# Two-layer graph attention on eight cores: score, outputs and scaling interleaved within a pair of key tiles

## The chip, the cores and the metric

One Trainium2 chip; the kernel runs on all 8 of its cores, each with its own element of the batch. The metric is the device time in microseconds of the slowest core.

## What is computed

The input `x` is 8 x 2048 x 256, `adj` a 2048 x 2048 matrix of zeros and ones. Layer 0 is multi-head attention (4 heads of 64) in which the keys are cut into chunks of 256 and the softmax is taken within a chunk; layer 1 is a graph attention layer with one head. The part that matters here:

```
scores = einsum('bhnd,bhjcd->bhnjc', q, kc) / sqrt(Dh)
scores = clip(scores, -10, 10)
scores = where(mask == 0, -10, scores)
attn   = softmax(scores, axis=-1)          # over the 256 keys of a chunk
ctx    = einsum('bhnjc,bhjcd->bhnd', attn, vc)
out    = layernorm(ctx @ Wo.T + bo + x) * gamma + beta
x      = layernorm(x + out)
```

Since each chunk has a softmax of its own, the outputs of every chunk are divided by their own sums before they are added up over the chunks.

## The kernel before

The queries are cut into 4 blocks of 512. Within a block, the first layer walks over 32 steps: two pairs of heads, and for each the 16 key tiles of 128 keys. Two steps, which are the two tiles of one chunk for one pair of heads, make a *pair* `p`; a block has 16 pairs, the layer 64 (`p` from 0 to 63). `attend` on each engine runs over *slots* `u` = 0 to 15 of block `n`; slot `p = 16 n + u`. The engines run their own instruction lists in order, and semaphores written out by hand tie them together:

- TensorE, `score(n, s)` (line 1341): six matmuls write the scores of one step, keys by queries, for both heads, into one half of the PSUM tile `S`. There are two halves, so the score of step `t` waits until VectorE has clipped step `t-2`.
- VectorE, `clip(n, s)` (line 871): one instruction on 128 x 1024 takes the scores through both limits and the mask into `probs`. It waits for its score.
- ScalarE, `exps` (line 642): the exponential, in place.
- GpSimd, `rest` (line 477): for 12 of every 16 key tiles (all but 1, 5, 9 and 15) what the upper 16 bits of a probability leave over, into `prest`.
- TensorE, `pv(v)` (lines 1368 to 1372): outputs of one head for both tiles of a pair, `LAG` = 2 slots behind the scores. `v = 2p` is the first head of pair `p`, `v = 2p + 1` the second. A split tile takes 12 short matmuls, one that isn't split 4 in full precision, recorded as 8. The first head's outputs go to bank 0 of `R` in even pairs and to bank 2 in odd ones; the second head's always go to bank 1.
- VectorE, `recip(p)` (line 879) and `scale(p)` (lines 898, 900, 903): the outputs of pair `p` are multiplied by the reciprocals of their sums. Even pairs take one multiplication (line 898). Odd pairs take a multiplication in PSUM (line 900) and an addition to the even pair's result (line 903).
- GpSimd, `accumulate` (line 471): adds the scaled outputs up.

Because bank 1 serves every pair, `pv` has the wait `o_scaled >= v // 2 - 1 + x` (x is 0 for the first head, 1 for the second): the second head's outputs of pair `p` wait for the scaling of pair `p-1`, the first head's for that of pair `p-2`.

In slot `p`, TensorE issues `score(2u)`, `score(2u+1)`, `pv(2(p-2))`, `pv(2(p-2)+1)`, and after them what else belongs to the slot: transposes of the adjacency matrix for the next block (line 1287), of the context (1392) and of the finished rows (1419), and the output projection (1295). VectorE issues `recip(p-3)`, `scale(p-3)`, some work of the residual and the layer norm (`dve_mix_pre`), `clip(2u)`, more such work (`dve_mix_mid`, and `mix_rest`, line 940, in slot 13), `clip(2u+1)`, and again such work (`dve_mix_post`). In the first block, `bo_place` (lines 966, 968) stands at the end of slot 3.

Of the kernel before, what the change touches and what calls it, by code (L numbers as in the profile page):

```python
# [34 lines left out]
def adj_resnorm_kernel(nc, x, adj, Wq, bq, Wk, bk, Wv, bv, Wo, bo, gamma, beta, W1, a1, out):  # L35
# [25 lines left out]
    LAG = 2  # L61
# [9 lines left out]
    with ExitStack() as ctx:  # L71
# [159 lines left out]
        def blk(n):  # L231

            return bass.ts(n, BLK)
# [68 lines left out]
        def tile(t):  # L302

            return t % MT
# [9 lines left out]
        def pair_banks(p):  # L314

            return R[:, p % 2:p % 2 + 2, :]
# [487 lines left out]
        def _(dve):  # L804
# [58 lines left out]
            def clip(n, s):  # L863

                t = n * STEPS + s
                dve.wait_ge(scored, t + 1)
                if n > 0 and s in (0, CH):
                    dve.wait_ge(lim_made, n * 2 * NT + (NT if s == 0 else 2 * NT))
                if n == 0 and s < MT and s % KT == 0:
                    dve.wait_ge(lim_made, s // KT + 1)  # L870
                dve.scalar_tensor_tensor(probs[:, t % SLOTS, :, :], S[:, t % 2, :, :], -CLIP,  # L871
                                         limit[:, tile(t), blk(n)].unsqueeze(1).to_broadcast([P, 2, BLK]),
                                         ALU.max, ALU.min).then_inc(clipped, 1)

            def recip(p):

                sums = pair_banks(p)[:, :, 0:NT * DV].rearrange("p b (t d) -> p b t d", t=NT)[:, :, :, DH]
                dve.wait_ge(pv_done, 2 * p + 2 + AHEAD)
                dve.reciprocal(rz[:, p % 2, :, :], sums).then_inc(rz_made, 1)

            def scale(p):


                n, g = p // (2 * CH), p // CH % 2
                dve.wait_ge(rz_made, p + 1)
                if p == 2:
                    dve.wait_ge(v_split, NB + AHEAD)
                into_ctx = p % CH < 2
                dst = ctxs[:, :, g * P:(g + 1) * P] if into_ctx else osb[:, p // 2 % OSB, :, :]
                dst = dst.rearrange("p t (b d) -> p b t d", b=2)  # L890
                o = pair_banks(p)[:, :, 0:NT * DV].rearrange("p b (t d) -> p b t d", t=NT)[:, :, :, 0:DH]
                by_sums = rz[:, p % 2, :, :].unsqueeze(3).to_broadcast([P, 2, NT, DH])
                if p % 2 == 0:
                    if not into_ctx:
                        dve.wait_ge(summed, adds(p - 2) + AHEAD)
                    elif n > 0:
                        dve.wait_ge(cT_psum, n * 2 - 1 + g + AHEAD)
                    dve.tensor_tensor(dst, o, by_sums, ALU.mult).then_inc(o_scaled, 1)  # L898
                else:
                    dve.tensor_tensor(o, o, by_sums, ALU.mult).then_inc(o_inplace, 1)  # L900
                    dve.wait_ge(o_inplace, p // 2 + 1)
                    dve.wait_ge(o_scaled, p)
                    dve.tensor_tensor(dst, o, dst, ALU.add).then_inc(o_scaled, 1)  # L903
# [110 lines left out]
            def attend(n, first):  # L1014

                for u in range(SLOT):
                    p = n * SLOT + u
                    if p > LAG:
                        recip(p - LAG - 1)
                        scale(p - LAG - 1)  # L1020
                    if n > 1 and u == 0:
                        shifts(1, n - 2)
                    if not first and u in dve_mix_pre:
                        dve_mix_pre[u](n - 1)
                    clip(n, 2 * u)
                    if n > 1 and u in (2, 3):
                        x1T_rest(n - 2, u - 2)
                    if not first and u in dve_mix_mid:
                        dve_mix_mid[u](n - 1)
                    if u == 13:  # L1030
                        mix_rest(n, 0)
                    clip(n, 2 * u + 1)
                    if first and u < 2:
                        v_value_in(NB - 2 + u)
                    if first and u == 3:
                        bo_place()
                    if first and u in dve_w1:
                        dve_w1[u]()
                    if not first and u in dve_mix_post:
                        dve_mix_post[u](n - 1)  # L1040
# [214 lines left out]
        def _(pe):  # L1255
# [73 lines left out]
            def score(n, s, no_wait=False):  # L1329

                t = n * STEPS + s
                m, o = tile(t), t % STEPS // MT
                if n == 0 and o == 0 and m % NT == 0:
                    pe.wait_ge(k_split, m // NT + 1 + AHEAD)
                if not no_wait:
                    pe.wait_ge(clipped, t - 1)
                passes = ((0, 0), (1, 0), (0, 1))
                for kk, qk in passes:
                    for e in range(2):
                        rows_e = slice(e * DH, (e + 1) * DH)  # L1340
                        last = pe.matmul(S[:, t % 2, e, :], lhsT=K[rows_e, kk, o, m * P:(m + 1) * P],  # L1341
                                         rhs=Q[rows_e, n, qk * FT + o, :],
                                         start=(kk, qk) == passes[0], stop=(kk, qk) == passes[-1])
                last.then_inc(scored, 1)

            def pv(v):

                j, x = v % MT // 2, v % 2
                h = v % STEPS // MT * 2 + sub_head(v)
                made = v - x + 2  # L1350
                if v < MT and v % NT == 0:
                    pe.wait_ge(v_split, v // NT + 1 + AHEAD)
                if v == 2:
                    pe.wait_ge(lim_made, NT + 1)
                if x == 0:
                    pe.wait_ge(exped, made)
                    pe.wait_ge(pool_rest_made, rests(made - 1))
                if v > 2:
                    pe.wait_ge(o_scaled, v // 2 - 1 + x)
                for q in range(NT):  # L1360
                    cols = slice(q * P, (q + 1) * P)
                    for i in range(KT):
                        m, slot = j * KT + i, (v - x + i) % SLOTS
                        o = R[:, bank(v), q * DV:(q + 1) * DV]
                        e = sub_head(v)
                        if m in SPLIT_TILES:
                            hi, rest = pbf[:, slot, e, cols], prest[:, slot, e, cols]
                            pe.matmul(o, lhsT=hi, rhs=Vp[:, m, 0, h, :], start=i == 0, stop=False)  # L1368
                            pe.matmul(o[:, 0:DH], lhsT=hi, rhs=Vp[:, m, 1, h, 0:DH], start=False, stop=False)  # L1369
                            last = pe.matmul(o, lhsT=rest, rhs=Vp[:, m, 0, h, :], start=False, stop=i == KT - 1)  # L1370
                        else:
                            last = pe.matmul(o, lhsT=probs[:, slot, e, cols], rhs=V[:, m, h * DV:(h + 1) * DV],  # L1372
                                             start=i == 0, stop=i == KT - 1)
                last.then_inc(pv_done, 1)
# [51 lines left out]
            def attend(n, first):  # L1426


                adj = FIRST_ADJ if first else ADJ
                for u in range(SLOT):  # L1430
                    p = n * SLOT + u
                    score(n, 2 * u, no_wait=p == 0)
                    if first and u == 0:
                        pe.wait_ge(k_split, NB + AHEAD)
                    score(n, 2 * u + 1, no_wait=p == 0)
                    if first and u < 2:
                        v(NB - 2 + u)
                    if first and u in FIRST_LIMITS:
                        for i in FIRST_LIMITS[u]:
                            transpose_adj(0, i)  # L1440
                    if first and u == LAG:
                        pe.wait_ge(v_made, NB + AHEAD)
                        pe.wait_ge(v_ones, 2)
                    if p >= LAG:
                        pv(2 * (p - LAG))
                        pv(2 * (p - LAG) + 1)
                    if n > 1 and u in (1, 2):
                        x1T(n - 2, u - 1)
                    if not first and u in pe_mix:
                        pe_mix[u](n - 1)  # L1450
                    if n < NB - 1 and u in adj:
                        transpose_adj(n + 1, adj.index(u))
                    if u == 12:
                        mix_T(n, 0)
# [172 lines left out]
```

## Time and profile before

| | us |
|---|---|
| median of 3 runs (lowest to highest) | 493.68 (492.42 to 493.74) |
| the profiled execution's own time | 491.72 |
| its span, slowest of the cores | 489.9 |
| TensorE busy (modelled) | 437.5 |
| VectorE busy | 401.1 |
| GpSimd busy | 350.2 |
| ScalarE busy | 317.5 |

The first layer's slots 3 to 63 take the stretch from 60.53 to 321.20 us. The profile has one page of sums for the slowest core, and views that are asked of the trace: busy time of each engine by stretch, the waits, and the instructions in order of time. A matmul's recorded end is modelled and includes its way through the array, so lengths on TensorE are best read from start to start.

### The profile page before, as it was taken

The page shows a single profiled execution, that of the slowest core. Times are in us where ns is not written, and L with a number is a line of the kernel's source. Part 1 is how long each engine was busy: PE and PEld are TensorE (multiplying, and loading weights), DVE is VectorE, ACT ScalarE, POOL GpSimd, SP SyncE. Part 2 cuts the span into 40 slices and gives each one's busy share as a digit, 9 for nine tenths or more (in the row PEclk, how much of TensorE's full clock was granted, in tenths as well). Part 3 has the DMA queues.
Part 4 walks back from the last instruction along what each step waited for, and adds up shares of the span by engine and source line. Part 5 has one row for each costly group of instructions (what it writes and reads, how often), then busy time and mean ns, then how long its engine had stood idle before and what let it go on. Part 6 is the DMA issues. An engine that isn't in the chain of part 4 may idle for free.

```text
span 489.9 us, 12324 instructions; the slowest of 8 cores (487.1 to 489.9 us)
## 1 busy us (share of the span) xinstructions
PE 437.5 (89%) x5211; PEld 317.8 (65%) x5211; DVE 401.1 (82%) x712; ACT 317.5 (65%) x405; POOL 350.2 (71%) x299
## 2 busy tenths in 40 slices
PE   4998999999999989999899999888549999999992
PEld 3564766777776757776667767576317776676781
DVE  2546799999989898999999999979888799784734
ACT  2345867868548868659677557455346867969770
POOL 1342869888898899898897898879734465564661
PEclk9999999999999999999999999999667999999998
DMA  6999501560001034112211010000100000100102
GB/s 170 171 133 138 79 2 22 111 88 1 3 2 44 3 44 88 23 27 42 26 21 44 1 46 1 1 28 17 44 0 1 2 1 1 44 1 0 45 1 86
DMA packets 17238, 19.66 MB, mean 40 GB/s; under 512 B 1312, under 2 KB 15648, under 8 KB 17184
## 3 DMA queue, kind: packets, MB, share of 16 engines
q0 software_dynamic: 7488, 8.39, 12.4%
q1 hardware_dynamic: 9696, 10.49, 7.8%
q8 instruction: 41, 0.67, 0.6%
q14 instruction: 13, 0.11, 0.1%
HBM read 23.07 MB, written 2.10 MB: 51 GB/s over the span
## 4 chain that ended last, share of the span: by engine, by line
PE 48%; DVE 27%; ACT 9%; POOL 8%; issue 5%; DMA 1%; POOLq 0%; ACTq 0%; DVEq 0%
PE R L1372 9%; PE S L1341 9%; DVE probs L871 9%; PE S L1295 5%; POOL prest L477 5%; PE R L1295 4%; DVE R L1055 3%; PE S L1491 3%; PE S L1490 3%; PE S L1492 3%; PE R L1368 3%; ACT probs L642 3%; DVE st L907 2%; PE R L1369 2%; PE R L1469 2%
## 5 line engine op out<-in xcount | busy, mean ns | idle before, releaser
L477 POOL TENSOR_TENSOR prest<-probs 128x1024 f16<-128x1024 f32 x96 | 182.7, 1917 | 40.4 <-ACT probs L642 40.0
L642 ACT ACTIVATE probs<-probs,lift 128x1024 f32<-128x1024 f32 x128 | 145.5, 1148 | 80.6 <-DVE probs L871 80.2
L871 DVE SCALAR_TENSOR_TENSOR probs<-S,limit 128x1024 f32<-128x1024 f32 x128 | 151.2, 1213 | 2.1 <-PE S L1341 1.8
L1341 PE MATMUL S<-Q,K 64*128 64x512 f16 x768 | 96.4, 378 | 10.0 <-DVE probs L871 8.8
L1368 PE MATMUL R<-V,probs 128*128 128x65 f16 x768 | 100.7, 194 | 4.1 <-DVE osb L898 1.6
L1368 PEld LDWEIGHTS R<-V,probs 128*128 128x128 bf16 x768 | 83.6, 113 | 29.9 <-issue 18.2
L1369 PE MATMUL R<-V,probs 128*128 128x64 f16 x768 | 100.6, 194 | 0.0
L1370 PE MATMUL R<-V,prest 128*128 128x65 f16 x768 | 99.4, 192 | 0.0
L1372 PE MATMUL R<-V,probs 128*128 128x65 f32 x512 | 89.7, 288 | 0.0
L1372 PEld LDWEIGHTS R<-V,probs 128*128 128x128 f32 x512 | 76.7, 190 | 0.0
L248 POOL TENSOR_TENSOR prest<-probs 128x1024 f16<-128x1024 f32 x24 | 45.4, 1893 | 39.0 <-ACT probs L750 39.0
L1370 PEld LDWEIGHTS R<-V,prest 128*128 128x128 f16 x768 | 72.4, 99 | 0.0
L1369 PEld LDWEIGHTS R<-V,probs 128*128 128x128 bf16 x768 | 72.0, 98 | 0.0
L1492 PE MATMUL S<-V,prest 128*128 128x257 f16 x256 | 70.5, 275 | 0.0
L1341 PEld LDWEIGHTS S<-Q,K 64*128 64x128 f16 x768 | 30.8, 94 | 51.6 <-DVE probs L871 17.3
L1490 PE MATMUL S<-V,probs 128*128 128x257 f16 x192 | 53.3, 278 | 1.2 <-DVE r L1114 1.2
L1491 PE MATMUL S<-V,probs 128*128 128x256 f16 x192 | 53.8, 280 | 0.0
L711 ACT ACTIVATE R<-K,s 128x512 f32<-128x512 f32 x64 | 42.9, 678 | 11.3 <-DVE probs L1152 11.2
L1055 DVE SCALAR_TENSOR_TENSOR R<-limit,s,R 128x512 f32<-128x512 bf16 x56 | 41.9, 749 | 2.7 <-ACT s L661 2.2
L1152 DVE SCALAR_TENSOR_TENSOR probs<-limit,R 128x512 f32<-128x512 bf16 x48 | 32.6, 681 | 13.1 <-PE R L1469 12.5
L750 ACT ACTIVATE probs<-probs,g_lift 128x1024 f32<-128x1024 f32 x24 | 27.5, 1147 | 12.9 <-DVE probs L1152 12.9
L471 POOL TENSOR_TENSOR ctxs<-ctxs,osb 128x512 f32<-128x512 f32 x24 | 31.0, 1292 | 2.5 <-DVE osb L903 2.5
(173 smaller groups left out, 768.1 us busy)
## 6 DMA issues: line engine op xcount, KB each, us to landing
limit<-adj POOLq DMA_DIRECT2D x12, 512.0 KB, 12.8
xin<-x SPq DMA_DIRECT2D x5, 512.0 KB, 4.0
Q<-x1t SPq DMA_DIRECT2D x4, 512.0 KB, 2.9
out<-x1t SPq DMA_DIRECT2D x3, 512.0 KB, 3.2
probs<-x SPq DMA_DIRECT2D x2, 512.0 KB, 10.1
Q<-adj POOLq DMA_DIRECT2D x4, 256.0 KB, 4.2
x1t<-x SPq DMA_DIRECT2D x1, 512.0 KB, 8.9
WTh<-adj POOLq DMA_DIRECT2D x2, 256.0 KB, 4.1
```

The source lines that it names most:

```text
L477: pool.tensor_tensor(prest[:, t % SLOTS, :, :], probs[:, t % SLOTS, :, :], pbf[:, t % SLOTS, :, :], ALU.subtract).then_inc(pool_rest_made, 1)
L642: act.activation(probs[:, t % SLOTS, :, :], probs[:, t % SLOTS, :, :], ACT.Exp, scale=1.0 / SC, bias=lift[:, 0:1]).then_inc(exped, 1)
L871: dve.scalar_tensor_tensor(probs[:, t % SLOTS, :, :], S[:, t % 2, :, :], -CLIP, limit[:, tile(t), blk(n)].unsqueeze(1).to_broadcast([P, 2, ...
L1055: dve.scalar_tensor_tensor(r, limit[:, m, blk(n)], s12[:, m, 1:2], r, ALU.min, ALU.max).then_inc(run_step, 1)
L1341: last = pe.matmul(S[:, t % 2, e, :], lhsT=K[rows_e, kk, o, m * P:(m + 1) * P], rhs=Q[rows_e, n, qk * FT + o, :], start=(kk, qk) == passes ...
L1368: pe.matmul(o, lhsT=hi, rhs=Vp[:, m, 0, h, :], start=i == 0, stop=False)
L1369: pe.matmul(o[:, 0:DH], lhsT=hi, rhs=Vp[:, m, 1, h, 0:DH], start=False, stop=False)
L1370: last = pe.matmul(o, lhsT=rest, rhs=Vp[:, m, 0, h, :], start=False, stop=i == KT - 1)
L1372: last = pe.matmul(o, lhsT=probs[:, slot, e, cols], rhs=V[:, m, h * DV:(h + 1) * DV], start=i == 0, stop=i == KT - 1)
L1490: pe.matmul(acc[:, 0:F + 1], lhsT=hi, rhs=Vg[:, m, 0, 0:F + 1], start=first, stop=False)
L1491: pe.matmul(acc[:, 1:F + 1], lhsT=hi, rhs=Vg[:, m, 1, 1:F + 1], start=False, stop=False)
L1492: last = pe.matmul(acc[:, 0:F + 1], lhsT=lo, rhs=Vg[:, m, 0, 0:F + 1], start=False, stop=end)
```

## The change

In the first layer, TensorE's order within a slot becomes score, outputs of the first head, score, outputs of the second head. VectorE's becomes clip, reciprocal and scaling, clip; the work of `dve_mix_pre` and the shifts of the layer norm stay ahead of the first clip, and so now stand ahead of the reciprocal too. No instruction is added or taken away, no wait is changed, and the other engines' lists stay as they are.

```diff
@@ block.vector, attend
                 for u in range(SLOT):
                     p = n * SLOT + u
-                    if p > LAG:
-                        recip(p - LAG - 1)
-                        scale(p - LAG - 1)
                     if n > 1 and u == 0:
                         shifts(1, n - 2)
                     if not first and u in dve_mix_pre:
                         dve_mix_pre[u](n - 1)
                     clip(n, 2 * u)
+                    if p > LAG:
+                        recip(p - LAG - 1)
+                        scale(p - LAG - 1)
                     if n > 1 and u in (2, 3):
                         x1T_rest(n - 2, u - 2)
@@ block.tensor, attend
                     score(n, 2 * u, no_wait=p == 0)
                     if first and u == 0:
                         pe.wait_ge(k_split, NB + AHEAD)
+                    if p > LAG:
+                        pv(2 * (p - LAG))
                     score(n, 2 * u + 1, no_wait=p == 0)
                     if first and u < 2:
                         v(NB - 2 + u)
@@
                     if first and u == LAG:
                         pe.wait_ge(v_made, NB + AHEAD)
                         pe.wait_ge(v_ones, 2)
+                    if p == LAG:
+                        pv(2 * (p - LAG))
                     if p >= LAG:
-                        pv(2 * (p - LAG))
                         pv(2 * (p - LAG) + 1)
```

## Rows read from the trace of the kernel before

**Rows 1.** Busy time by stretch (columns: stretch, length, engines, clock, DMA): slots 3 to 63.
```profile
60.53:321.20 260.67, 248.47 (x3757) 181.36 (x3756) 242.93 (x371) 179.35 (x180) 230.09 (x150) 1.00 0.16 30
```

**Rows 2.** Waits of TensorE, 122 to 332 us: total us, times, longest us.
```profile
PE S L1341 <- DVE probs L871: 8.4, 14, 1.0
PE R L1368 <- DVE osb L898: 1.6, 3, 0.6
PE R L1368 <- ACT probs L642: 1.5, 1, 1.5
```

**Rows 3.** Timeline of TensorE (start us, us, instruction): a short slot (15), a long slot (36).
```profile
111.35 1.47 PE L1341 MATMUL S<-Q,K 64*128 64x512 f16 x12
112.75 0.21 PE L1368 MATMUL R<-V,probs 128*128 128x65 f16 x1
...
113.50 0.19 PE L1368 MATMUL R<-V,probs 128*128 128x65 f16 x1
...
114.32 0.61 PE L1341 MATMUL S<-Q,K 64*128 64x512 f16 x4
...
199.73 1.47 PE L1341 MATMUL S<-Q,K 64*128 64x512 f16 x12
...
202.51 0.19 PE L1368 MATMUL R<-V,probs 128*128 128x65 f16 x1
...
203.97 1.47 PE L1341 MATMUL S<-Q,K 64*128 64x512 f16 x12
```

**Rows 4.** Timeline of VectorE, slots 13 to 15: a clip and the scalings.
```profile
106.05 1.21 DVE L871 SCALAR_TENSOR_TENSOR probs<-S,limit 128x1024 f32<-128x1024 f32 x1
107.18 0.20 DVE L879 RECIPROCAL rz<-R 128x8 f32<-128x8 f32 x1
107.41 0.70 DVE L900 TENSOR_TENSOR R<-R,rz 128x512 f32<-128x512 f32 x1
108.15 0.69 DVE L903 TENSOR_TENSOR osb<-R,osb 128x512 f32<-128x512 f32 x1
...
111.25 0.69 DVE L898 TENSOR_TENSOR osb<-R,rz 128x512 f32<-128x512 f32 x1
112.22 2.35 DVE L871 SCALAR_TENSOR_TENSOR probs<-S,limit 128x1024 f32<-128x1024 f32 x2 [0.27 <-PE S L1341]
```

**Rows 5.** Timelines of VectorE and TensorE, slot 45: a scaling, and outputs that waited for it.
```profile
241.17 0.69 DVE L898 TENSOR_TENSOR osb<-R,rz 128x512 f32<-128x512 f32 x1
...
241.92 0.20 PE L1368 MATMUL R<-V,probs 128*128 128x65 f16 x1 [0.47 <-DVE osb L898]
```

**Rows 6.** Timeline of TensorE: output projection (slot 37) and transposes (slot 39) behind the outputs.
```profile
206.84 0.27 PE L1295 MATMUL R<-rows,mdiag 128*128 128x256 f16 x1
...
208.46 0.39 PE L1341 MATMUL S<-Q,K 64*128 64x512 f16 x2
...
217.09 0.61 PE L1287 MATMUL R<-identb,WTl 128*128 128x128 bf16 x8
217.63 0.39 PE L1341 MATMUL S<-Q,K 64*128 64x512 f16 x2
```

**Rows 7.** Timeline of VectorE: work of other kinds in slot 3 and in slot 45.
```profile
64.06 2.07 DVE L968 SCALAR_TENSOR_TENSOR rows<-s1diag,ident,rows 128x256 f16<-128x256 f16 x1
...
243.23 0.68 DVE L940 TENSOR_TENSOR cTl<-R,cTh 128x512 f16<-128x512 f32 x1
...
244.96 0.42 DVE L907 BATCH_NORM_STATS2 st<-r 128x6 f32<-128x256 f32 x1
```

**Rows 8.** The page, costliest groups: GpSimd's share of the probabilities.
```profile
L477 POOL TENSOR_TENSOR prest<-probs 128x1024 f16<-128x1024 f32 x96 | 182.7, 1917 | 40.4 <-ACT probs L642 40.0
```

**Rows 9.** Busy time by stretch, between the layers: columns as in the group above of that view.
```profile
338.00:342.00 4.00, 2.22 (x19) 1.71 (x17) 3.93 (x13) 2.88 (x12) 3.49 (x7) 1.00 0.00 0
342.00:346.00 4.00, 0.78 (x2) 0.00 (x0) 3.93 (x12) 0.00 (x0) 3.84 (x7) 0.95 0.01 2
346.00:350.00 4.00, 1.74 (x8) 1.43 (x8) 3.79 (x11) 2.66 (x5) 3.69 (x9) 0.50 0.00 2
```

## The prediction

> **What bounds the kernel now.** I read the busy time of the one stretch that the change touches, the waits in it, and then the instructions in order of time, slot by slot. Slots 3 to 63 take 260.67 us, with TensorE recorded as busy for 248.47 and VectorE for 242.93, at full granted clock [rows 1]. Both are close to full, so the order in which each hands work to the other matters more than any one duration.
>
> The reader should see two kinds of slot on TensorE. Where both tiles of the pair are split it is short: 111.35 to the next score at 114.32, 2.97 us. Where one tile is in full precision it is long: 199.73 to 203.97, 4.24 us [rows 3]. Tiles 1, 5, 9 and 15 are not split, so of eight pairs numbers 0, 2, 4 and 7 are long, and with the lag of two the slots with u mod 8 = 2, 4, 6 and 1. In these two slots TensorE waits for nothing. Of the 61 slots 31 are short and 30 long: 31 x 2.97 + 30 x 4.24 = 219.3 us. The step from outputs to a score costs 0.07: the second outputs take 0.82 up to the next score (113.50 to 114.32), the same 24 matmuls of the first outputs 0.75 (112.75 to 113.50). Behind the outputs come groups of transposes, 0.54 us from the first to the next score, less that step 0.47; and the projection's two tiles, 1.62 less 0.07, 1.55 [rows 6]. The code has 37 such groups in these slots (11, 10, 12 and 4 in the four blocks) and 6 projection visits: 26.7 us. TensorE's own work is thus 246.0 us, and 14.7 us of the stretch are waits. The view of the waits names most of them: scores that wait for a clip, 8.4 us in 14 places from 122 us on, and outputs that wait for a scaling, 1.6 [rows 2].
>
> **What the change removes.** The score waits. VectorE now clips the first tile as soon as it is scored, and between a clip and the score that reuses its half of S there lie outputs of one head. At best all 14.7 us go, and no more, because TensorE's own work stays.
>
> **What it adds.** In slot p the second head's outputs (of pair p-2) need the scaling of pair p-3, because both use bank 1. Before, VectorE did that scaling first in slot p, while TensorE was in the two scores. Now it stands behind the first clip, and that clip waits for the first score of the same slot. So there is a closed chain within one slot: first score, clip, reciprocal, scaling, second head's outputs, next slot's first score. The next score stands behind the waiting outputs in TensorE's list, and so do the slot's transposes and projection; behind the late score wait the next clip, and then ScalarE and GpSimd.
>
> Its links: from the start of a score to its clip, with VectorE waiting, 111.35 to 112.22, 0.87 [rows 3, 4]. Clip to reciprocal 1.13, reciprocal to multiplication 0.23; even pairs then take 0.69; odd pairs 0.74 to the addition and 0.69 for it [rows 4]. Scaling's end to the outputs: 241.86 to 241.92, 0.06, in one of the three places where this very wait ends last today [rows 2, 5]. So the second outputs start no earlier than 0.87 + 1.13 + 0.23 + 0.69 + 0.06 = 2.98 us into the slot where an even pair is scaled (odd slots), and 3.72 where an odd one is (even slots). Without the wait they would start at 2.15 in a short and 2.78 in a long slot, since the same work precedes them in another order (113.50 and 202.51 less their slots' starts) [rows 3]. The added waits:
> short odd slots 0.83, 24 of them, 19.9 us; long odd 0.20, 7 of them, 1.4; short even 1.57, 7 of them, 11.0; long even 0.94, 23 of them, 21.6. Together 53.9 us. Nothing hides them: the first outputs and the second score, which lie ahead, are inside the 2.15 and 2.78 already.
>
> **Smaller terms.** (a) VectorE has some slack in a short odd slot: its second clip is over 0.87 + 2 x 1.13 + 0.23 + 0.69 = 4.05 us in, and its next clip is due at 2.98 + 0.82 + 0.87 = 4.67. Work of another kind above these 0.62 us delays the next chain: 2.07 in slot 3, so 1.5 once; 0.68 + 0.42 in slot 13, so 0.5 in each of three blocks [rows 7]. Together 3.0. In the other slots the extra work fits, most of all where TensorE has transposes of its own. (b) Two groups of transposes, in slots 3 and 4, now stand ahead of the waiting outputs, inside the wait: -0.9. (c) Two more changes per slot between scores and outputs, at the 0.07 above, 0 to 8.5 us over 61 slots. They lie in front of the wait, except in the few long odd slots; I take 0. (d) GpSimd and ScalarE: the second clip ends later in its slot, and the first head's outputs come 0.70 us earlier in theirs (half of the 1.40 from 111.35 to 112.75), two slots on. GpSimd needs 1.917 us for each tile [rows 8]. Walking through a block with the longer slots, the smallest margin that I find is 1.8 us, in slot 0, so I take 0; the bound is 0 to 6 us. (e) TensorE's wait for the exponential behind slot 63, 1.5 us [rows 2], is mostly filled by the longer last slot: -1.2.
>
> **The sum.** 246.0 + 53.9 + 3.0 - 0.9 = 302.0 us for slots 3 to 63, against 260.7: +41.3, less 1.2, +40.1. The profiled execution's own time is 491.7, so 531.8. The median of the runs shown stands 2.0 above it, so 534 for the median. TensorE's recorded busy time in place of my count of its work (248.47 for 246.0) [rows 1] would give 2.5 more; a recorded matmul reaches into a wait that follows it, so I keep the count. If each link of the chain is 0.1 us shorter or longer in all than in the slots that I read, 6 us go either way.
>
> **Rivals.** First, faster: the scaling is ready in time, and only the removed waits count. It decides at one point: the time from the first score to the scaling's end must be under 2.15 us in short slots and 2.78 in long ones. Then 14.7 us go at best: 493.7 - 14.7 = 479. For it speaks that VectorE idles for 18 us of the stretch [rows 1] and that score waits are the largest of today's [rows 2]; against it that score, clip, reciprocal and multiplication take 2.92 us one behind the other [rows 4].
>
> Second, the old waits stay beside the new: the scores still wait for clips, or the first outputs for GpSimd. 534 + 14.7 = 548. Against it: the second clip is over about 0.4 us into the next slot, and the second score comes 1.45 in.
>
> Third, a smaller loss: the links overlap in odd slots, and only even ones, with the odd pairs' addition, wait. 11.0 + 21.6 - 14.7 = 17.9, so about 512. No row shows such an overlap.
>
> Fourth, the clock. TensorE's idle time would come in gaps of 0.2 to 1.6 us in each slot, with 246 of 302 us busy. The trace stays at the upper level (2.4 GHz) through a stretch with 2.22 of 4.00 us busy, and goes to half (1.2 GHz) only behind one with 0.78 of 4.00 [rows 9], so I expect no fall. Half the clock throughout would add some 246 us, about 740 in all, and less where it falls for part of the time. The Trainium skill, TensorE: Matmul & The Clock Gate, section "A second HAM failure mode: psum-queue depth-cycling", tells of a kernel whose short idle spells between groups of matmuls made the clock swing between its two levels; by that rule this fourth case would come true. The rows named above speak against it here.
>
> That the change doesn't do what it says I take as excluded: both orders are written out, and each engine follows its list.
>
> **How the numbers follow.** Forecast 0.78; old waits stay 0.09; smaller loss 0.04; clock 0.04; faster 0.05. The forecast's own span reaches 6 us down for the links, some more for my walk, and up by the bounds of the links, (c), (d) and the busy time, not all at once. The range 520 to 549 takes in these and the second rival. About 0.3% is what a measurement of this kernel can tell from no change. Faster 0.05, from the first rival; same 0.01, where its gain and a part of the chain cancel; slower 0.94, the rest.
>
> **What would show it.** Each step has its sign in the profile after. The waits of TensorE should be led by the second outputs, for the scalings, with about 50 us over some 55 places, and score waits should be near nothing. The clip that starts a slot should wait for its score, 0.87 behind it. Short slots should take 3.8 (odd) and 4.5 us (even), long ones 4.4 and 5.2, before their transposes; a block should take about 80 us where it takes 70. The second layer and the clock should stay. It would be wrong if the second outputs start 2.15 us into short slots, if the clock falls in the first layer, or if the first outputs wait for GpSimd in most slots.

## The result, and the profile after

The changed kernel takes 547.44 us (median of 4 runs, 546.3 to 548.98) where the one before takes 493.16 in the same session: a ratio of 1.1103, 95% interval 1.107 to 1.1136. The profiled execution took 546.42 us. The forecast was 534 in a range of 520 to 549: the direction and the chain came as forecast, and the loss is 54 us where 40 were worked out. Slow executions, most of them with one die at a lower clock throughout, are left out of every ratio in this document, but not out of the medians.

The page after: the granted clock, and the three groups that carry the first layer (busy us, mean ns of one | idle time of the engine before them, and what ended it).

```profile
PEclk9999989999999989999989999979977799999998
...
L871 DVE SCALAR_TENSOR_TENSOR probs<-S,limit 128x1024 f32<-128x1024 f32 x128 | 155.7, 1219 | 50.5 <-PE S L1341 49.5
L1368 PE MATMUL R<-V,probs 128*128 128x65 f16 x768 | 106.5, 197 | 46.2 <-DVE osb L903 23.1
...
L1341 PE MATMUL S<-Q,K 64*128 64x512 f16 x768 | 108.1, 389 | 1.2 <-DVE K L842 1.2
```

Clips now wait 49.5 us for scores, outputs wait 46.2, mostly for scalings, and scores wait for no clip any more. The busy time of the stretch from slot 3 to slot 63, as in [rows 1]:

```profile
61.48:377.36 315.88, 270.76 (x3763) 186.10 (x3763) 253.70 (x371) 180.81 (x180) 233.67 (x151) 0.97 0.12 25
```

It takes 315.9 us where it took 260.7: the whole loss lies here. The mean granted clock is 0.97, no longer 1.00. TensorE's waits from 122 us to the end of the first layer (total us, times, longest), as in [rows 2]:

```profile
PE R L1368 <- DVE osb L903: 19.1, 20, 1.3
PE R L1368 <- DVE ctxs L903: 8.0, 6, 2.2
PE R L1368 <- DVE osb L898: 6.3, 11, 0.6
PE R L1368 <- DVE ctxs L898: 3.4, 6, 0.6
```

All 43 are second outputs that wait for a scaling; nothing else is left. Over the whole first layer there are 51 such waits with 46.0 us, where the prediction named about 50 us over some 55 places. The timelines of VectorE and TensorE, for a short odd slot (15, from 126.04) and a long even one (18, from 139.32), as in [rows 3, 4]:

```profile
126.91 1.23 DVE L871 SCALAR_TENSOR_TENSOR probs<-S,limit 128x1024 f32<-128x1024 f32 x1 [1.71 <-PE S L1341]
128.05 0.20 DVE L879 RECIPROCAL rz<-R 128x8 f32<-128x8 f32 x1
128.28 0.69 DVE L898 TENSOR_TENSOR osb<-R,rz 128x512 f32<-128x512 f32 x1
...
141.56 0.70 DVE L900 TENSOR_TENSOR R<-R,rz 128x512 f32<-128x512 f32 x1
142.29 0.69 DVE L903 TENSOR_TENSOR osb<-R,osb 128x512 f32<-128x512 f32 x1
...
126.04 0.82 PE L1341 MATMUL S<-Q,K 64*128 64x512 f16 x6
...
127.64 0.82 PE L1341 MATMUL S<-Q,K 64*128 64x512 f16 x6
...
129.03 0.20 PE L1368 MATMUL R<-V,probs 128*128 128x65 f16 x1 [0.57 <-DVE osb L898]
...
129.86 0.39 PE L1341 MATMUL S<-Q,K 64*128 64x512 f16 x2
...
139.32 0.82 PE L1341 MATMUL S<-Q,K 64*128 64x512 f16 x6
...
143.04 0.21 PE L1368 MATMUL R<-V,probs 128*128 128x65 f16 x1 [0.67 <-DVE osb L903]
...
144.52 0.39 PE L1341 MATMUL S<-Q,K 64*128 64x512 f16 x2
```

Here is the chain. The clip waits 1.71 us for the score and starts 0.87 us behind it; reciprocal and multiplication follow; the second outputs start 2.99 us into the odd slot and 3.72 into the even one (2.98 and 3.72 were forecast). The slots take 3.82 and 5.20 us.

That is not all. In some slots the clip starts late, and behind the longest waits TensorE runs at half its clock. The worst places are slot 12 of the later blocks and slots 4 and 8 of the first. The timelines of VectorE, GpSimd and TensorE around slot 12 of the second block, which starts at 190.13:

```profile
189.84 2.44 DVE L974 TENSOR_TENSOR r<-r,rows 128x1024 f32<-128x1024 f32 x1
192.20 1.21 DVE L871 SCALAR_TENSOR_TENSOR probs<-S,limit 128x1024 f32<-128x1024 f32 x1
...
189.30 4.72 POOL L477 TENSOR_TENSOR prest<-probs 128x1024 f16<-128x1024 f32 x2 [2.22 <-ACT probs L642]
...
195.04 0.20 PE L1368 MATMUL R<-V,probs 128*128 128x65 f16 x1 [1.87 <-DVE ctxs L903]
```

The multiplication by gamma (line 974) takes 2.44 us. In the kernel before it takes half of that; there it started ahead of GpSimd's instructions:

```profile
164.17 1.22 DVE L974 TENSOR_TENSOR r<-r,rows 128x1024 f32<-128x1024 f32 x1
...
164.70 4.29 POOL L477 TENSOR_TENSOR prest<-probs 128x1024 f16<-128x1024 f32 x2 [2.13 <-ACT probs L642]
```

So the clip of slot 12 starts at 192.20, 2.07 us into the slot instead of 0.87, and the outputs wait 1.87 us. The busy time behind it, in steps of 2 us (PE first; the granted clock is the third number from the right):

```profile
191.00:193.00 2.00, 2.00 (x26) 1.49 (x24) 2.00 (x2) 1.11 (x2) 2.00 (x2) 1.00 0.00 0
193.00:195.00 2.00, 0.17 (x2) 0.00 (x0) 1.93 (x5) 1.15 (x1) 2.00 (x2) 1.00 0.00 0
195.00:197.00 2.00, 1.96 (x20) 1.97 (x21) 2.00 (x4) 0.85 (x1) 2.00 (x3) 0.67 0.05 8
197.00:199.00 2.00, 2.00 (x12) 1.01 (x11) 0.10 (x1) 0.89 (x2) 1.98 (x3) 0.50 0.56 71
199.00:201.00 2.00, 1.96 (x34) 1.00 (x30) 1.56 (x3) 0.33 (x1) 0.54 (x1) 0.98 1.01 187
```

TensorE is idle from about 193 to 195, and then runs at 1.2 GHz until about 199. Reading slot by slot on the profiled core, against what slots of the same kind take elsewhere:

| slots | late starts, us | half clock, us |
|---|---|---|
| 4, 5, 6, 8, 9 (first block) | 4.0 | 2.4 |
| 28, 29, 30 | 1.8 | 1.6 |
| 44, 45, 46 | 1.5 | 0.9 |
| 57, 60, 61, 62 | 2.3 | 2.3 |
| sum | 9.6 | 7.2 |

I had 3.0 for the first column and nothing for the second. 302.0 + 6.6 + 7.2 = 315.8, the length of the stretch.

The largest single late start, 2.7 us in slot 4, stands behind the work at the end of slot 3. VectorE and GpSimd there, after the change:

```profile
65.46 1.35 DVE L966 TENSOR_SCALAR rows<-s1diag,ident 128x256 f16<-128x256 f16 x1
...
64.83 3.87 POOL L477 TENSOR_TENSOR prest<-probs 128x1024 f16<-128x1024 f32 x2 [0.32 <-ACT probs L642]
```

and in the kernel before:

```profile
63.75 0.28 DVE L966 TENSOR_SCALAR rows<-s1diag,ident 128x256 f16<-128x256 f16 x1
```

### The profile page after: what moved, and what is told of

Its sections match the earlier page's. It is cut to its first block, busy times and chain, and to the rows that moved or that the text cites. A ratio compares the mean times of both kernels' runs of the same rounds, so it can differ in the third digit from the quotient of the medians.

```text
span 544.6 us, 12309 instructions; the slowest of 8 cores (538.7 to 544.6 us)
## 1 busy us (share of the span) xinstructions
PE 456.1 (84%) x5196; PEld 321.8 (59%) x5211; DVE 411.4 (76%) x712; ACT 318.2 (58%) x405; POOL 351.9 (65%) x299
## 4 chain that ended last, share of the span: by engine, by line
PE 47%; DVE 36%; issue 9%; ACT 5%; DMA 1%; POOL 1%; POOLq 0%; ACTq 0%; DVEq 0%
DVE probs L871 9%; PE S L1341 9%; PE R L1372 8%; PE S L1295 5%; DVE R L900 4%; PE R L1295 4%; PE R L1368 4%; DVE osb L903 3%; DVE R L1055 3%; PE S L1493 3%; PE S L1494 3%; PE S L1495 3%; PE R L1287 2%; DVE osb L898 2%; PE R L1369 2%
## 5 line engine op out<-in xcount | busy, mean ns | idle before, releaser
L871 DVE SCALAR_TENSOR_TENSOR probs<-S,limit 128x1024 f32<-128x1024 f32 x128 | 155.7, 1219 | 50.5 <-PE S L1341 49.5
L1368 PE MATMUL R<-V,probs 128*128 128x65 f16 x768 | 106.5, 197 | 46.2 <-DVE osb L903 23.1
L1368 PEld LDWEIGHTS R<-V,probs 128*128 128x128 bf16 x768 | 83.6, 113 | 103.0 <-DVE osb L903 34.0
L1341 PE MATMUL S<-Q,K 64*128 64x512 f16 x768 | 108.1, 389 | 1.2 <-DVE K L842 1.2
L1369 PE MATMUL R<-V,probs 128*128 128x64 f16 x768 | 105.8, 197 | 0.0
L1370 PE MATMUL R<-V,prest 128*128 128x65 f16 x768 | 104.4, 194 | 0.0
L1372 PE MATMUL R<-V,probs 128*128 128x65 f32 x512 | 93.9, 292 | 0.0
L1370 PEld LDWEIGHTS R<-V,prest 128*128 128x128 f16 x768 | 74.2, 101 | 0.0
L1369 PEld LDWEIGHTS R<-V,probs 128*128 128x128 bf16 x768 | 73.9, 100 | 0.0
L711 ACT ACTIVATE R<-K,s 128x512 f32<-128x512 f32 x64 | 42.8, 678 | 11.1 <-DVE probs L1152 11.0
L1341 PEld LDWEIGHTS S<-Q,K 64*128 64x128 f16 x768 | 27.6, 95 | 29.6 <-issue 5.3
## 6 DMA issues: line engine op xcount, KB each, us to landing
Q<-adj POOLq DMA_DIRECT2D x4, 256.0 KB, 4.0
x1t<-x SPq DMA_DIRECT2D x1, 512.0 KB, 12.8
WTh<-adj POOLq DMA_DIRECT2D x2, 256.0 KB, 3.9
```

## The experiments

The theory: the loss is the closed chain that VectorE's new order makes, plus late starts that VectorE's lengthened other work causes, plus half clock behind the longest waits. All runs are compared with the kernel before on the same chip.

**TensorE's order alone.** VectorE keeps scaling first.

```diff
@@ block.vector, attend (against the changed kernel)
+                    if p > LAG:
+                        recip(p - LAG - 1)
+                        scale(p - LAG - 1)
                     ...
                     clip(n, 2 * u)
-                    if p > LAG:
-                        recip(p - LAG - 1)
-                        scale(p - LAG - 1)
```

> TensorE's new order alone; VectorE scales ahead of the first clip, as before. Theory (the loss is the chain first score, clip, scaling, second outputs within one slot, which needs the scaling behind the clip): no chain, second outputs start about 2.2 us into short slots, and the score waits behind the second clip go: 480 to 493 us, about 486. Rival (changing between scores and outputs twice as often, or outputs that come earlier and wait for GpSimd, is what costs): 505 or more.

500.17 us, ratio 1.0161 (1.0138 to 1.0184). The chain is gone, but the gain that I expected isn't there: the time lies between theory and rival. The timeline of TensorE, slot 15:

```profile
116.10 0.82 PE L1341 MATMUL S<-Q,K 64*128 64x512 f16 x6
...
117.69 0.82 PE L1341 MATMUL S<-Q,K 64*128 64x512 f16 x6
...
119.28 0.39 PE L1341 MATMUL S<-Q,K 64*128 64x512 f16 x2
```

With nothing to wait for, the short slot takes 3.18 us where it took 2.97 [rows 3], and a long one 4.45 where it took 4.24. Changing once more from scores to outputs and back costs 0.21 us per slot, 12.8 us over 61 slots. The score waits have shrunk (2.4 us in 5 places from 122 us on, against 8.4 in 14 [rows 2]); the 0.21 outweighs that. From the first clip of slot 3 to that of slot 63 seven cores take 265.4 us, where the kernel before takes 258.0 on all eight. Why the additional change costs 0.21 us is not shown.

**VectorE's order alone.** TensorE keeps score, score, outputs, outputs.

```diff
@@ block.vector, attend (against the kernel before)
-                    if p > LAG:
-                        recip(p - LAG - 1)
-                        scale(p - LAG - 1)
                     ...
                     clip(n, 2 * u)
+                    if p > LAG:
+                        recip(p - LAG - 1)
+                        scale(p - LAG - 1)
```

> VectorE's new order alone; TensorE does both scores and then both outputs, as before. Theory (chain): the scaling still stands behind the clip that waits for the slot's first score, so second outputs start 2.99 us (odd slots) and 3.72 us (even) into the slot, as with both parts: 540 to 550 us. Rival (the loss needs the interleaving on TensorE): below 510, near 493.

547.85 us, ratio 1.1124 (1.1092 to 1.1155), the same as with both parts. TensorE's waits from 122 us on:

```profile
PE R L1368 <- DVE osb L903: 19.3, 19, 1.4
PE R L1368 <- DVE ctxs L903: 8.6, 6, 2.3
PE R L1368 <- DVE osb L898: 7.1, 11, 0.7
PE R L1368 <- DVE ctxs L898: 4.1, 6, 0.7
```

The same waits at the same places; the second outputs start 2.99 and 3.72 us into odd and even slots here too. So VectorE's order carries the whole loss. The interleaving on TensorE, which alone costs 0.21 us a slot, costs nothing on top, since it lies in front of the wait.

**Reciprocal first.** The changed kernel with one link of the chain taken out.

```diff
+                    if p > LAG:
+                        recip(p - LAG - 1)
                     ...
                     clip(n, 2 * u)
                     if p > LAG:
-                        recip(p - LAG - 1)
                         scale(p - LAG - 1)
```

> The changed kernel, but the reciprocal goes back ahead of the first clip, and only the scaling stays behind it. Theory (every link of the chain counts in full): the chain is 0.23 us shorter in 54 slots and 0.20 in 7, so 13.8 us less: about 534 us; more is gained where the shorter waits keep TensorE's clock up. Rival (the scaling is not the link that ends last, or the clock alone makes the excess): 545 to 549.

539.97 us, ratio 1.0955 (1.0899 to 1.1012): 7.5 us less, where 13.8 were expected. Most slots show the link in full: second outputs 2.74 us into odd slots and 3.48 into even ones, 0.24 sooner. The seven long odd slots gain nothing; there they start at 2.98 as with TensorE's order alone, where nothing waits for the chain. One core came down from a span of 544.6 to 530.7. But the slowest core counts, and in this run that was core 3 with 537.3 us and a mean clock of 0.942. So the clock had to be tested by itself.

**Work added in front of the longest waits.** TensorE repeats scores that it has just made, and so isn't idle there.

```diff
-            def score(n, s, no_wait=False):
+            def score(n, s, no_wait=False, again=0):
                 ...
-                for kk, qk in passes:
+                for kk, qk in passes * (1 + again):
                 ...
-                    score(n, 2 * u + 1, no_wait=p == 0)
+                    score(n, 2 * u + 1, no_wait=p == 0, again=({4: 4, 8: 3} if first else {12: 2}).get(u, 0))
```

> The changed kernel with work added: TensorE repeats the second score in slot 4 (4 times) and slot 8 (3 times) of the first block and in slot 12 (twice) of the other blocks, 13 x 0.70 us in all, in front of its longest waits. Theory (the granted clock falls to half behind these waits, and about 7 us of the loss are slots run at half clock): no fall in the first layer, 538 to 543 us, faster for added work. Rival (the slower slots have another cause, the clock is only a sign of it): 547 or more.

541.08 us, ratio 1.0977 (1.0937 to 1.1017): 6.4 us faster with 13 more scores. The busy time from 61 to 377 us, on core 1, of the changed kernel:

```profile
61.00:377.00 316.00, 271.16 (x3760) 186.65 (x3757) 253.38 (x372) 180.08 (x179) 232.81 (x150) 0.96 0.13 25
```

and of this one:

```profile
61.00:377.00 316.00, 276.24 (x3941) 190.25 (x3939) 259.09 (x385) 183.62 (x188) 236.88 (x154) 1.00 0.14 25
```

From the first clip of slot 3 to that of slot 63 the eight cores took 310.0 to 313.3 us in the changed kernel; here seven of them take 305.0 to 305.5 (the eighth, which still fell once, 307.5). Half clock was worth 5 to 8 us.

**Reciprocal first, with the same work added.**

```diff
+                    if p > LAG:
+                        recip(p - LAG - 1)
                     ...
                     if p > LAG:
-                        recip(p - LAG - 1)
                         scale(p - LAG - 1)
                 ...
-                    score(n, 2 * u + 1, no_wait=p == 0)
+                    score(n, 2 * u + 1, no_wait=p == 0, again=({4: 4, 8: 3} if first else {12: 2}).get(u, 0))
```

> Reciprocal ahead of the first clip, as in e3_recip_first, and TensorE repeats the second score as in e4_fill. Theory (each link of the chain counts in full, and what the earlier run kept back was the clock of its slowest cores): 13 us less than e4_fill's 541.1, about 528. Rival (only half of a shorter link comes back): 534.

529.02 us, ratio 1.0744 (1.0721 to 1.0768), 12.1 us less than the run before. All eight cores take 293.9 us between the two clips, against 305.0. The edit is the sum of the last two. TensorE's waits from 122 us on:

```profile
PE R L1369 <- DVE osb L903: 14.4, 19, 1.1
PE R L1369 <- DVE osb L898: 4.3, 13, 0.3
```

The shorter link is worth 0.24 us in some 48 slots. It is worth nothing in the long odd ones, and at most 0.1 us either way in the six late ones (4, 6 and 8 of the first block, 12 of the others), whose clips wait for other work and not for a score. So 11.1 us come back between the two clips and not 13.8; what the earlier run kept back beyond that was clock.

**The gamma multiplication moved.** In the changed kernel it goes to where GpSimd waits for it, and the statistics behind it go to slot 14.

```diff
             dve_mix_pre = {..., 10: lambda g: shifts(0, g),
-                           13: lambda g: mix_stats2(g, 2), 14: lambda g: mean(1, g)}
-            dve_mix_mid = {4: lambda g: mix_rest(g, 1), 8: lambda g: mix_stats1(g, 2, 3)}
+            dve_mix_mid = {4: lambda g: mix_rest(g, 1), 8: lambda g: mix_stats1(g, 2, 3),
+                           12: lambda g: y_gamma(g), 14: lambda g: [mix_stats2(g, 0, 1, 2, 3), mean(1, g)]}
             dve_mix_post = {...,
-                            11: lambda g: y_gamma(g), 12: lambda g: mix_stats2(g, 0, 1), 13: lambda g: mix_stats2(g, 3)}
```

> The changed kernel, with the gamma multiplication (line 974 there) moved from the end of slot 11 to between the scaling and the second clip of slot 12, where GpSimd waits for it, and the statistics of slots 12 and 13 moved to slot 14 behind the scaling. Theory (the multiplication takes 2.4 us instead of 1.2 because it starts while GpSimd works on the probabilities and waits for that to end; this makes slot 12 late and its long wait lets the clock fall): it takes 1.2 us again, slot 12 waits no longer than other even slots, and 5.4 us of late starts and 4.8 us at half clock go in blocks 1 to 3: about 537 us. Rival (it takes 2.4 us wherever it stands, or the clock falls there anyhow): 543 or more.

540.19 us, ratio 1.0984 (1.0952 to 1.1015), 7.2 us less where 10 were expected. The edit moves two things, the multiplication and the statistics. The line of the multiplication (shortest/median/longest ns, first and last start):

```profile
L974 DVE TENSOR_TENSOR r<-r,rows x3: 1215/1217/1217, 193.6 to 355.1; 128x1024 f32<-128x1024 f32 x3
```

and GpSimd's timeline around the first of them:

```profile
189.21 3.78 POOL L477 TENSOR_TENSOR prest<-probs 128x1024 f16<-128x1024 f32 x2 [2.21 <-ACT probs L642]
194.91 2.51 POOL L493 TENSOR_TENSOR r<-r,x1t 128x512 f32<-128x512 f32 x2 [1.93 <-DVE r L974]
```

It takes 1.22 us again, GpSimd's two instructions take 3.78 where they took 4.72, and slot 12 takes 5.63 to 5.64 us in all three blocks where it took 7.94, 6.83 and 8.82. The missing 3 us went to slot 0 (below) and to the first block, where the clock still falls on every core, for longest on core 3 (307.8 us between the two clips, against 303.5 to 304.8 on the others).

**The same, with added work in slots 4 and 8 of the first block.**

```diff
-                    score(n, 2 * u + 1, no_wait=p == 0)
+                    score(n, 2 * u + 1, no_wait=p == 0, again=({4: 4, 8: 3} if first else {}).get(u, 0))
```

> As the run before this one, and TensorE repeats the second score in slots 4 (4 times) and 8 (3 times) of the first block. Theory: the clock stays up in all of the first layer and only the chain and the late starts of the first block (some 4 us) are left of the loss: 534 to 537 us on all cores alike. Rival (something besides chain, late starts and clock costs several us): 540 or more.

544.23 us, ratio 1.1044 (1.1008 to 1.108): no faster than without the added work (4 us more by the medians, with intervals that overlap), a miss. Four cores took 301.1 to 301.2 us between the two clips, and four 310.3 to 310.6. The busy time of core 0, of the second group, at slot 0 of the third block and behind it:

```profile
208.00:210.00 2.00, 0.48 (x6) 0.00 (x0) 1.93 (x4) 2.00 (x4) 1.03 (x1) 1.00 0.00 0
...
212.00:214.00 2.00, 2.00 (x15) 1.02 (x11) 0.76 (x1) 2.00 (x3) 1.99 (x3) 0.50 0.45 39
```

and of core 1, of the first group, at the same work:

```profile
206.00:208.00 2.00, 0.51 (x6) 0.02 (x2) 1.93 (x4) 2.00 (x4) 1.06 (x1) 1.00 0.00 0
...
210.00:212.00 2.00, 2.00 (x26) 1.50 (x22) 1.29 (x2) 2.00 (x3) 1.99 (x3) 1.00 0.24 31
```

The moved statistics made the variance step late, so the shifts of slot 0 waited for it ahead of the clip, and the second outputs waited 2.1 us. Behind the same idle time one core fell to half clock and the other did not; what decides between them is not shown.

**The same, with added work in that slot too.**

```diff
-                    score(n, 2 * u + 1, no_wait=p == 0)
+                    score(n, 2 * u + 1, no_wait=p == 0, again=({4: 4, 8: 3} if first else {0: 2} if n > 1 else {}).get(u, 0))
```

> As e6_gamma_fill, and TensorE also repeats the second score twice in slot 0 of the third and fourth blocks, where that run's second outputs waited 2.1 us and four of its cores fell to half clock. Theory (chain, late starts and clock are all there is): no core falls in the first layer, all cores like the four undisturbed ones of that run (span 530): 531 to 534 us, the time that was predicted for the change. Rival (those four cores fell for another reason): 540 or more.

537.89 us, ratio 1.0898 (1.088 to 1.0917). All cores take 301.1 to 301.2 us between the two clips, with a mean clock of 0.973 or 0.974 over the whole execution: no core falls. The device time is 4 us over my expectation all the same; cores reach slot 3 between 59.1 and 63.0 us here (58.9 to 61.8 in the kernel before), a spread that lies ahead of the change, and I took the early ones. What follows slot 63 takes 1 us longer too (170.7 to 171.3 against 169.7 to 170.4).

**Can the kernel before be made faster this way?** If what counts is how early in its slot VectorE scales, slot 13 is the place to look: statistics that wait for GpSimd stand ahead of the scaling, which is where the three waits of [rows 2, 5] are. First attempt: all statistics and the means to the end of slot 14.

```diff
-                           13: lambda g: mix_stats2(g, 2), 14: lambda g: mean(1, g)}
             ...
-                            11: lambda g: y_gamma(g), 12: lambda g: mix_stats2(g, 0, 1), 13: lambda g: mix_stats2(g, 3)}
+                            11: lambda g: y_gamma(g), 14: lambda g: [mix_stats2(g, 0, 1, 2, 3), mean(1, g)]}
```

> The kernel before, with one step moved: the second layer norm's statistics and means leave slots 12 to 14 for the end of slot 14, so that the scaling of slot 13 no longer stands behind a wait for GpSimd. Theory (what counts is how early in its slot VectorE scales; in the kernel before, slot 13 is where the second outputs wait for it): those waits of 0.6 us and the score waits of slots 13 and 14 go, some 2 us in each of three blocks: 485 to 490 us. Rival (the late work only moves its wait to slots 15 and 0): 492 to 494.

493.81 us, ratio 1.0031 (1.0006 to 1.0056), a miss. Slot 13 took 2.97 us instead of 4.24, but the variance step came later, and slot 0 took 4.97 us instead of 3.93. What is left, 2.0 us between the two clips (256.0 against 258.0), is lost again behind slot 63, where seven cores take 171.6 to 172.3 us to the end instead of 169.7 to 170.4. Second, all four statistics at the end of slot 13:

```diff
-                           13: lambda g: mix_stats2(g, 2), 14: lambda g: mean(1, g)}
+                           14: lambda g: mean(1, g)}
             ...
-                            11: lambda g: y_gamma(g), 12: lambda g: mix_stats2(g, 0, 1), 13: lambda g: mix_stats2(g, 3)}
+                            11: lambda g: y_gamma(g), 13: lambda g: mix_stats2(g, 0, 1, 2, 3)}
```

> The kernel before, with the second layer norm's four statistics all at the end of slot 13 and the means left at the start of slot 14. Theory (the wait for GpSimd ahead of the scaling in slot 13 costs the second outputs 0.6 us and the next score as much; the run that moved the means to the end of slot 14 gave its gain back in slot 0, where the shifts waited for the variance step): slot 13 takes 2.97 us, slot 0 stays, about 1.4 us less in three blocks: 487 to 490 us. Rival (the lost time only moves on to slot 14): 492 to 494.

492.64 us, ratio 0.9978 (0.9951 to 1.0006), not told apart from no change, and a miss. Six executions took 489.8 to 491.1 us; in five others, of 494.2 to 497.4, one or two cores had a mean clock of 0.953 to 0.963 instead of about 0.97, and the slowest core counts. Third, two and two:

```diff
             dve_mix_pre = {..., 10: lambda g: shifts(0, g),
-                           13: lambda g: mix_stats2(g, 2), 14: lambda g: mean(1, g)}
-            dve_mix_mid = {4: lambda g: mix_rest(g, 1), 8: lambda g: mix_stats1(g, 2, 3)}
+            dve_mix_mid = {4: lambda g: mix_rest(g, 1), 8: lambda g: mix_stats1(g, 2, 3),
+                           14: lambda g: [mix_stats2(g, 2, 3), mean(1, g)]}
             dve_mix_post = {..., 11: lambda g: y_gamma(g),
-                            12: lambda g: mix_stats2(g, 0, 1), 13: lambda g: mix_stats2(g, 3)}
+                            13: lambda g: mix_stats2(g, 0, 1)}
```

> The kernel before, with two of the statistics at the end of slot 13, the other two and the means in slot 14 between the clips, behind the scaling. Theory: as the run before this one, and slot 14's second outputs wait less for their scaling, while the variance step comes 0.4 us later to slot 0: 487 to 490 us. Rival: slot 0 pays again, 492 to 494.

490.4 us, ratio 0.9937 (0.9921 to 0.9952): 0.6% faster than the kernel before, with six executions, and a miss by 0.4 us of the 487 to 490 expected. The waits of TensorE, and below them of VectorE, from 122 us on:

```profile
PE S L1341 <- DVE probs L871: 6.8, 11, 1.3
...
DVE nmr L934 <- POOL rs L443: 2.1, 2, 1.4
```

The scalings' waits for `osb` of line 898 are gone from the list; slot 13 takes 2.97 us. Some of the gain is still given back in slot 0, where the shifts wait for the variance step. The profiled executions of the second and third attempts take alike 255.9 to 256.1 us between the two clips and 168.9 to 169.5 behind them, so it is not shown that the third is better than the second.

## Why the prediction was right in its chain and short in its size

- **What bounds the kernel, and what the change removes.** As forecast: the score waits went, all of them.
- **The chain.** Shown. Second outputs start at 2.99 and 3.72 us against 2.98 and 3.72; plain slots take 3.82, 4.46, 4.56 and 5.19 us against 3.80, 4.44, 4.54 and 5.18 that follow from the added waits. VectorE's order alone gives the whole loss, and a shorter link gives 0.24 us back in some 48 of 61 slots. With the clock kept up and most late starts of the later blocks gone, the time between the two clips is 301.2 us against 258.0, +43.2, of which 5.7 are late starts that are left. The 37.5 that remain are the chain, where the sum had 38.3 without term (a), over one slot more. In the long odd slots the match is partly luck: TensorE's own work in the new order takes the same 2.98 us there as the chain.
- **Term (a), late starts: the step that failed.** "In the other slots the extra work fits" was wrong, and so was slot 3: 3.0 us were put down, 9.6 came. I took the durations of VectorE's own work from the kernel before, where gamma and line 966 start ahead of GpSimd's work. In the new order they start behind it: 2.44 us for gamma instead of 1.22; in the first block 1.35 instead of 0.28 for line 966, which the sum had left out, and up to 2.23 instead of 1.36 for line 814. Moving gamma away from GpSimd's work brought its 1.22 us back (shown). For the first block the trace has line 966 end at 66.81, 0.08 us after a GpSimd instruction does, as gamma ends after one; no run took it away, so the cause there is argued.
- **The fourth rival, the clock, came true in part.** I gave it 0.04 as something that holds or doesn't, and a fall of the clock in the first layer was one of the signs by which the prediction would be wrong. Behind the plain waits of 0.6 to 1.3 us the clock stayed up, as [rows 9] led me to expect; behind waits that the late starts stretched, like the 1.87 us of slot 12, it fell, there until about 199, and so on most cores, though not on all behind each such wait. It cost 7.2 us on the profiled core; keeping TensorE busy there gave 6.4 us of device time back. By the rule of the Trainium skill that the prediction cites (TensorE: Matmul & The Clock Gate, "A second HAM failure mode: psum-queue depth-cycling") the many short gaps would have done it. The trace agrees that the clock of such a loop can swing between the two levels, but the short gaps alone did not do it here: with work in front of the longest waits, core 1 stayed at 1.00 through slots 3 to 63 with a wait of up to 1.3 us in most of them. My bound had weighed only the plain waits, not those that term (a) makes longer.
- **Term (c), the changes between scores and outputs.** 0.21 us a slot, 12.8 us in all, measured alone; my upper bound was 8.5. Taking 0 in the sum was right, since it lies in front of the wait and shortens it, and VectorE's order alone is no faster. For the rival "faster" it decides: TensorE's order alone, without the chain, is 1.6% slower than before, not 14.7 us faster.
- **Term (d), and the old waits.** 0 as taken: no output waited for GpSimd or ScalarE from 122 us on. For term (e), -1.2, the exponential's 1.5 us behind slot 63 went, but 1.1 us for a scaling came in its place.
- **Range and signs.** The range held the time at its upper end, which stood there for the second rival; that rival did not happen, and the time came near it by term (a) and the clock. That the range held it is luck in this part.

On why gamma takes twice as long: the trace shows that it begins while one of GpSimd's instructions runs (189.30 to 191.19) and ends 1.1 us after that one does (192.27), and that in the kernel before, where gamma began first, GpSimd's pair took 4.29 us instead of 3.78. The Trainium skill, SBUF — State Buffer, "SBUF: two separate sides", says that a VectorE instruction with two inputs in SBUF and a GpSimd instruction that reads SBUF share a pair of ports, and that whichever starts first holds it for its whole length. The trace agrees in both orders: 2.44 against 1.22 us, and 4.29 against 3.78.

## What to carry to other kernels

When an instruction moves behind another on an in-order engine, look for the closed loop it makes: if its result is needed in the same round by the engine that feeds the instruction now ahead of it, the round gets at least as long as the loop, and work that lies inside the loop hides none of it. Cost the other work on that engine with the partners it will meet in the new order, not with its durations from the old one. And when a forecast adds waits to TensorE, price the longest of them apart from the mean: one wait that is stretched past the others can drop the clock for the slots behind it.

## What the runs showed of the hardware that I had not expected

- Behind equal idle time (0.48 and 0.51 us busy in 2 us) with equal work, one core fell to 1.2 GHz and another stayed at 2.4. The cores of that execution differed by over 9 us in the first layer (310.6 against 301.1), and the slowest one counts.
- Work that nobody needs made the kernel faster: 13 repeated scores in front of the longest waits, 6.4 us less.
- One more change from scores (64-row weights, 512 columns) to outputs (64 or 65 columns) and back costs TensorE 0.21 us (3.18 against 2.97 in slot 15), with nothing to wait for.
